# Scaled rows of a windowed attention made tile by tile in the loop, in place of all at once before it

**Profile.** The page is one execution under the profiler, slowest core; times in us unless marked ns, Lnnn a source line. Parts: engine busy times, 40 slices in busy tenths (PEclk is TensorE's granted clock), DMA queues, the critical chain, the costliest instruction groups (busy, mean ns, idle before and its releaser), DMA issues.

```text
span 869.5 us, 13631 instructions
## 1 busy us (share of the span) xinstructions
PE 618.4 (71%) x3257; PEld 316.3 (36%) x3257; DVE 816.6 (94%) x1163; ACT 790.0 (91%) x1868; POOL 185.5 (21%) x242
## 2 busy tenths in 40 slices
PE   5679999999976666667666576666667666675764
PEld 4668877877853221212112121211212122121211
DVE  6769998998987999999999999999999999999996
ACT  3777877877877999999999999999999999999997
POOL 4425445445431211010101101011010101101010
PEclk9989999999995555555555555555555555555555
DMA  6000022041524100000000000000000000000000
GB/s 176 2 1 13 17 49 43 14 64 27 57 38 86 24 1 21 12 9 21 0 21 0 21 12 9 21 0 21 9 12 12 9 21 0 21 12 9 21 0 6
DMA packets 58996, 19.84 MB, mean 23 GB/s; under 512 B 48988, under 2 KB 58593, under 8 KB 58849
## 3 DMA queue, kind: packets, MB, share of 16 engines
q1 hardware_dynamic: 58976, 19.62, 11.1%
HBM read 13.84 MB, written 5.77 MB: 23 GB/s over the span
## 4 chain that ended last, share of the span: by engine, by line
ACT 44%; issue 30%; PE 12%; DVE 10%; SPq 1%; POOL 1%; DMA 1%; ACTq 1%; DVEq 0%; POOLq 0%
ACT ps L582 29%; ACT sp L564 9%; DVE lnm L860 6%; PE ps L1215 2%; PE ps L1193 2%; PE ps L1175 2%; PE ps L1163 2%; ACT xkT L673 2%; ACT pTs L479 1%; PE ps L1208 1%; DVE yTs L732 1%; PE ps L1144 1%; ACT vs L479 1%; DVE st L704 1%; ACT parts L646 1%
## 5 line engine op out<-in xcount | busy, mean ns | idle before, releaser
L860 DVE TENSOR_REDUCE lnm<-ps 128x1024 f32 (+1 forms) x512 | 586.8, 1212 | 6.0 <-PE ps L1215 5.2
L582 ACT ACTIVATE ps<-ps,lnm 128x1024 f32<-128x1024 f32 x512 | 557.7, 1092 | 5.7 <-DVE lnm L860 1.9
L1215 PE MATMUL ps<-kst,qst 48*128 48x512 bf16 x1024 | 303.2, 602 | 175.2 <-ACT ps L582 170.0
L1215 PEld LDWEIGHTS ps<-kst,qst 48*128 48x128 bf16 x1024 | 52.2, 101 | 406.1 <-ACT ps L582 376.5
L582 ACT ACTIVATION_READ_ACCUMULATOR ps<-ps,lnm (+1 forms) x512 | 102.4, 200 | 0.0
L448 POOL TENSOR_TENSOR fT<-fT,lnm 128x32 f32<-128x32 f32 x16 | 3.9, 246 | 458.3 <-ACT ps L582 458.3
L564 ACT ACTIVATE sp<-sp,z 128x128 f32<-128x128 f32 x256 | 99.0, 394 | 1.7 <-DVE z L839 1.5
L414 POOL TENSOR_TENSOR sp<-sp,z 128x512 f32<-128x512 f32 x64 | 65.3, 1041 | 120.0 <-DVE z L848 120.0
L1317 PE MATMUL ps<-xkT 128*128 128x128 f32 x128 | 39.1, 461 | 15.6 <-ACT ps L582 15.6
L564 ACT ACTIVATION_READ_ACCUMULATOR sp<-sp,z 128x1 f32 x256 | 49.6, 194 | 0.0
L350 POOL TENSOR_TENSOR fT<-fT,cst 128x16 f32<-128x16 f32 x15 | 43.6, 2908 | 1.2
(11 more groups left out here) (161 smaller groups left out, 657.9 us busy)
## 6 DMA issues: line engine op xcount, KB each, us to landing
qst<-scr_q SPq DMA_DIRECT2D x64, 96.0 KB, 2.4
scr_k<-parts SPq DMA_DIRECT2D x16, 96.0 KB, 1.9
scr_q<-parts SPq DMA_DIRECT2D x16, 96.0 KB, 2.0
kst<-scr_k SPq DMA_DIRECT2D x3, 384.0 KB
xs<-in_L_attn_x SPq DMA_DIRECT2D x4, 256.0 KB, 3.3
biasm<-in_alibi SPq DMA_DIRECT2D x1, 1024.0 KB, 5.4
scr_q<-parts SPq DMA_DIRECT2D x16, 64.0 KB, 1.8
out<-x SPq DMA_DIRECT2D x16, 64.0 KB, 1.6
```

The lines of the kernel that those rows point to most:

```text
L582: act.activation(bank(b, 2), bank(b, 2), ACT.Exp, bias=col(lnm), accum_out=col(lz)).then_inc(l_slots, 1)
L860: dve.tensor_reduce(lnm[:, bass.ds(t, 1), i:i + 1].rearrange("p a b -> p (a b)"), bank(b, 2), AX.X, ALU.max, negate=True).then_inc(l_max, 1)
L1215: last = pe.matmul(ps[:, b + n, :], qst[rows, h, :], kst[rows, c, h, :], start=True, stop=True)
```

**Starting point.**

| | before |
|---|---|
| median of 3 runs | 870.5 us (870.34 to 870.8) |
| the profiled execution | 871.28 us, span 869.5 us |
| busy in the span: PE, DVE, ACT, POOL | 71%, 94%, 91%, 21% |
| busy in 150 to 175 us, of 25: PE, DVE, ACT, POOL | 24.21, 22.91, 20.40, 11.62 us |
| granted TensorE clock in 25 to 75 us, 75 to 225 us, 275 to 450 us | 0.93, 1.00, 0.50 |

**Reference program.**

```python
xn = layernorm(x)                                  # [1, 2048, 128]
q = rmsnorm(xn @ wq.T, q_norm_w)                   # 16 heads of 64
k = rmsnorm(xn @ wk.T, k_norm_w)                   # 4 key heads of 64
v = xn @ wv.T
scores = q @ k.T / 8 + alibi_bias                  # causal, window of 64
x = x + softmax(scores) @ v @ wo.T + ternary_ffn(xn)
xn = layernorm(x)                                  # second layer:
x = x + attention_per_head_of_8(xn) + chosen_expert_ffn(xn)
```

**Modification.** For each tile POOL multiplies the row by its two scalars (`over_rms` of POOL, into the new buffers `xsc`), TensorE transposes both products into bank 4, and ScalarE copies them into `xqk`, of which there are two buffers; tiles 0 and 1 are made in the prologue, tile t + 2 is scaled and transposed in step t and copied in step t + 1. ScalarE's scalings and its copies into `xqT` and `xkT` are gone. The transposes and copies of the last weights move from step 0 of the loop into the prologue. `scaled_T` of ScalarE stands first in a step, and the transposes of the probabilities wait for it (`xqk_ready`).

```diff
--- before.py
+++ after.py
@@ -109,8 +109,9 @@
         x1 = sb("x1", [P, T, C])
         xnT = sb("xnT", [C, S])
         xkT = sb("xkT", [C, S])
-        xqf = sb("xqf", [C, 2, S])
-        xqT, xfT = xqf[:, 0, :], xqf[:, 1, :]
+        xfT = sb("xfT", [C, S])
+        xsc = sb("xsc", [P, 2, 2, C])
+        xqk = sb("xqk", [C, 2, 2, P])
 
 
         biasm = sb("biasm", [P, 2, 8, P])
@@ -144,7 +145,6 @@
         w_nat = xn1T[:, 0:4 * C].rearrange("p (a c) -> p a c", a=4)
         xn2 = sp[:, 0]
         prod = yTs[:, 1]
-        xsc = sp[:, 1].rearrange("p (u t k) c -> p u t k c", u=2, k=2)
 
         w1e = xkT[:, 0:FF]
         w2e = xkT[:, FF:2 * FF].rearrange("p (f c) -> p f c", f=FC)
@@ -198,10 +198,10 @@
 
             for t in range(4):
                 step(t, t % 2)
-            with eng.Fori(2, T // 2) as i:
+            with eng.Fori(2, T // 2 - 1) as i:
                 for u in (0, 1):
                     step(i * 2 + u, u)
-            for t in range(T, T + lag):
+            for t in range(T - 2, T + lag):
                 step(t, t % 2)
 
         def has(t, lag=0):
@@ -383,6 +383,16 @@
                 pool.tensor_tensor(win[:, u, :], xnT[:, tok(t)], cst[:, 3:4].broadcast_to([P, P]),
                                    ALU.add).then_inc(win_ready, 1)
 
+            def over_rms(t, u):
+
+                if later(t, 1):
+                    pool.wait_ge(xscT_done, t - 1)
+                pool.tensor_tensor(xsc[:, u],
+                                   x1[:, bass.ds(t, 1), :].rearrange("p a c -> p (a c)").unsqueeze(1)
+                                   .broadcast_to([P, 2, C]),
+                                   rqk[:, bass.ds(t, 1), :].rearrange("p a k -> p (a k)").unsqueeze(2)
+                                   .broadcast_to([P, 2, C]), ALU.mult).then_inc(xsc_ready, 1)
+
             rstd_a(0)
             rstd_b(0)
             rstd_a(1)
@@ -391,11 +401,15 @@
             rms(0)
             rstd_b(2)
             rstd_a(3)
+            pool.wait_ge(rms_ready, 1)
+            over_rms(0, 0)
+            over_rms(1, 1)
             rms(1)
             rstd_b(3)
             window(0, 0)
             rms(2)
             rms(3)
+            pool.wait_ge(rms_ready, NQ)
 
             def step(t, u):
                 v = 1 - u
@@ -405,6 +419,8 @@
                     power(rstd3[:, u:u + 1], mv3[:, u, 1:2], 0, 1).then_inc(rstd_ready, 1)
                 if has(t, -1) and (not isinstance(t, int) or t + 1 < T):
                     window(t + 1, v)
+                if has(t, -2):
+                    over_rms(t + 2, u)
 
                 def normalize(h):
 
@@ -492,22 +508,11 @@
                 copy(xfT[:, c * QUART:(c + 1) * QUART], bank(7), xf_copied, scale=rowsT[:, 10:11],
                      bias=rowsT[:, 11:12])
 
-            def over_rms(c):
-
-                act.wait_ge(rms_ready, c + 1)
-                if c > 1:
-                    act.wait_ge(xscT_done, c - 1)
-                for j in range(TQ):
-                    for k in (0, 1):
-                        t = c * TQ + j
-                        last = act.activation(xsc[:, c % 2, j, k], x1[:, t, :], ACT.Identity,
-                                              scale=rqk[:, t, k:k + 1])
-                last.then_inc(xsc_ready, 1)
-
-            def over_rms_T(c):
-                act.wait_ge(xscT_done, c + 1)
-                copy(xqT[:, c * QUART:(c + 1) * QUART], bank(4), xqk_ready)
-                copy(xkT[:, c * QUART:(c + 1) * QUART], bank(5), xqk_ready)
+            def scaled_T(t, u):
+
+                act.wait_ge(xscT_done, t + 1)
+                act.wait_ge(kv_done, t - 1)
+                copy(xqk[:, u].rearrange("p k n -> p (k n)"), ps[:, 4, 0:2 * P], xqk_ready)
 
             def ffn_norm(c):
 
@@ -536,14 +541,12 @@
             copy(wkvT[:].rearrange("p a b -> p (a b)"), bank(6), act_pro)
             ffn_normed(1)
             normed(2)
-            over_rms(0)
             ffn_norm(2)
             normed(3)
-            over_rms_T(0)
+            act.wait_ge(xscT_done, 2)
+            act.activation(xqk[:].rearrange("p u k n -> p (u k n)"), bank(4), ACT.Identity).then_inc(xqk_ready, 2)
             ffn_normed(2)
             ffn_norm(3)
-            over_rms(1)
-            ffn_normed(3)
 
             def last_weights():
                 act.wait_ge(pe_pro, 5)
@@ -559,6 +562,9 @@
                 act.activation(bin_row[:, 1], bin_v[:, 1], ACT.Identity)
                 copy(bin_row[:, 2], bin_v[:, 2], act_pro)
 
+            last_weights()
+            ffn_normed(3)
+
             def exps(t, u, a, b):
                 for s in range(a, b):
                     last = act.activation(sp[:, u, s, :], sp[:, u, s, :], ACT.Exp, bias=z0[:, u, 0, s:s + 1],
@@ -591,6 +597,8 @@
                 v = 1 - u
                 early(t, T, 0)
                 early(t, T + 1, 5, 6)
+                if has(t, -1) and later(t):
+                    scaled_T(t + 1, v)
                 if has(t):
                     act.wait_ge(kv_done, t + 1)
                     if later(t, 1):
@@ -604,11 +612,6 @@
                         copy(vs[BLK:P, u, 0, :], vs[BLK:P, v, 1, :], v_copied)
                     else:
                         own.then_inc(v_copied, 1)
-                if isinstance(t, int) and t == 0:
-                    over_rms_T(1)
-                    over_rms(2)
-                    over_rms(3)
-                    over_rms_T(2)
                 if has(t, 1):
                     copy_pT(t - 1, 0)
                 early(t, T, 1)
@@ -647,9 +650,6 @@
                     copy(parts[:, u, 0, 1], ps[:, 7, 2 * P:3 * P], p1_ready, bias=binT[:, 1:2])
                 if has(t):
                     exps(t, u, 4, 8).then_inc(exp_done, 1)
-                if isinstance(t, int) and t == 0:
-                    last_weights()
-                    over_rms_T(3)
                 if has(t):
                     act.wait_ge(nmax_ready, t * 2 + 2)
                     exps(t, u, 8, 16).then_inc(exp_done, 1)
@@ -1062,15 +1062,12 @@
                                      gram[:].rearrange("p k c -> p (k c)"), start=True, stop=True)
                 last.then_inc(gx_done, 1)
 
-            def over_rms(c):
-                pe.wait_ge(xsc_ready, c + 1)
-                if c:
-                    pe.wait_ge(xqk_ready, 2 * c)
-                if c == NQ - 1:
-                    pe.wait_ge(act_pro, 5)
+            def over_rms(t, u, col=0):
+                pe.wait_ge(xsc_ready, t + 1)
+                if later(t, 2):
+                    pe.wait_ge(pTa_copied, (t - 2) * 2)
                 for k in (0, 1):
-                    for j in range(TQ):
-                        last = pe.transpose(ps[:, 4 + k, j * P:(j + 1) * P], xsc[:, c % 2, j, k], ident[:])
+                    last = pe.transpose(ps[:, 4, col + k * P:col + (k + 1) * P], xsc[:, u, k], ident[:])
                 last.then_inc(xscT_done, 1)
 
             pe.wait_ge(consts, 9)
@@ -1101,15 +1098,14 @@
             pe.wait_ge(act_pro, 3)
             gram_x(2)
             normed(3)
-            over_rms(0)
+            over_rms(0, 0)
+            over_rms(1, 1, 2 * P)
             ffn_normed(2)
-            gram_x(3)
-            ffn_normed(3)
 
             def last_weights():
 
                 pe.wait_ge(wb_in, 16 * NWB)
-                pe.wait_ge(xqk_ready, 6)
+                pe.wait_ge(xqk_ready, 2)
                 for j in range(CH):
                     last = pe.transpose(ps[:, 4 + j // 4, (j % 4) * P:(j % 4 + 1) * P], wo_nat[:, j].rearrange("p r d -> p (r d)"), ident[:])
                 last.then_inc(pe_pro, 1)
@@ -1121,6 +1117,10 @@
                                         ident[:])
                 last.then_inc(pe_pro, 1)
 
+            last_weights()
+            gram_x(3)
+            ffn_normed(3)
+
             def sums_to_partitions():
 
                 pe.wait_ge(act_pro, 7)
@@ -1136,16 +1136,17 @@
             def project(t, u):
 
                 pe.wait_ge(win_ready, t + 1)
+                pe.wait_ge(xqk_ready, t + 1)
                 if later(t):
                     pe.wait_ge(bias_added, t * 2)
 
                 qv = ps[:, 0:2, :].rearrange("p c (g b a q) -> p c g a b q", g=2, b=2, a=2)
                 for j in range(CH):
-                    last = pe.matmul(qv[:, j // 4, j % 4 // 2, j % 2], wqT[:, j, :], xqT[:, tok(t)],
+                    last = pe.matmul(qv[:, j // 4, j % 4 // 2, j % 2], wqT[:, j, :], xqk[:, u, 0, :],
                                      start=True, stop=True)
                 last.then_inc(q_done, 1)
                 for j in range(2):
-                    pe.matmul(ps[:, 2, j * P:(j + 1) * P], wkvT[:, j, :], xkT[:, tok(t)], start=True, stop=True)
+                    pe.matmul(ps[:, 2, j * P:(j + 1) * P], wkvT[:, j, :], xqk[:, u, 1, :], start=True, stop=True)
                 last = pe.matmul(ps[:, 3, 0:2 * C], win[:, u, :], wkvT[:, 2:4, :].rearrange("p a b -> p (a b)"),
                                  start=True, stop=True)
```

(7 more changed lines are left out.)

**Estimate beforehand.** The prediction took a cycle through three engines, 12.9 us a tile, to bound the tile stage. From 870.5 us it took 6 for the ramp and added 10 for the loop: 874.5 us, range 869 to 880.

**After the run.** The edit hardly moved the run time (+0.26%).

| | before | after |
|---|---|---|
| median of 8 runs | 870.4 us (869.35 to 870.8) | 872.67 us (870.84 to 874.07) |
| ratio, 95% interval | | 1.0026, 1.0015 to 1.0037 |
| the profiled execution | 871.28 us, span 869.5 us | 872.81 us, span 871.0 us |
| ScalarE at the value copy of tile 1, of tile 15 | 57.13 us, 238.03 us | 50.52 us, 240.13 us |
| mean step between the two (14 steps) | 12.92 us | 13.54 us |

The change costs 2.3 us. The value copy of a tile (L600 before, L608 after) is a good marker, because ScalarE makes it near the head of every step. By this marker the start of the loop gained 6.6 us (57.13 - 50.52) and 14 steps lost 8.7 us (189.61 - 180.90). The second layer starts 1.9 us later and is as long as it was, within 0.4 us.

What follows compares the result with a forecast made beforehand.

Steps and rivals of the forecast that it cites:

- a ramp that gains 6: Start of the kernel, through tile 0's exponentials: ending near 50.5 us instead of 57.23, a gain of about 6 us.
- a loop that loses 10: Tile loop: value products delayed by ScalarE's copy, 0.8 us a tile, about 11 us in 14 steps, less perhaps 1.
- The strongest objection: Loop and ramp: ScalarE's wait costs only 0.3 us, 4 us in all, ramp gives 7, ending at 867.5; faster 0.18.

**Why the prediction was right, and where its sum was off.**

The forecast was 4 us slower, by a ramp that gains 6 and a loop that loses 10. Measured: 2.3 us slower, 872.67 against 870.4 us (ratio 1.0026, 1.0015 to 1.0037).

**The main cause of the loss.** ScalarE's copy of the scaled rows stands first in its step, behind the last exponential, and TensorE's probability transposes wait for it because both use PSUM bank 4. So TensorE stands still for 1.1 to 1.4 us in each of twelve steps, 14.9 us in all, and the transposes, scores and value products (probabilities times values) behind it come later: 13.54 in place of 12.92 us a step, 8.7 us over 14 steps, 7.8 of it in these twelve. With the same copy moved ahead of the last eight exponentials, and all work as in the changed kernel, the wait was gone, a step took 13.00 us and the kernel 865.5 us. That is 7.15 us less than the changed kernel and 0.6% less than the kernel before (ratio 0.994, 0.9923 to 0.9956).

**That the copy comes late and nearly its whole delay shows: right.** The prediction built the step from the kernel before: copy, signal to TensorE, transposes, scores, value products, 2.67 us after the last exponential in place of 1.85, so 0.8 us more a step. In the middle of the loop it measured 2.59 and 2.54 by turns, against 1.85 and 1.90: 0.74 and 0.64 us more. A second copy in the same place lengthened the step by 0.23 of its 0.26 us.

**That TensorE's added transposes cost nothing by themselves: right.** They were counted at 0.3 us of TensorE and not added to the cycle. With the transposes made twice in the loop, the step was 13.55 us against 13.54, and the kernel took 872.4 us.

**That POOL has room for the scaling: right.** Its 0.6 us fit into POOL's idle time, and the normalisation of the probabilities that follows on POOL still waited 6.37 us for VectorE.

**The size of the loop's loss: too high.** The prediction took 14 steps at 0.8 and took 1 us off, 10 us. The mean of the 14 steps is 0.62 us, 8.7 us in all. The term that was mis-sized is the delay in the middle of the loop: there the steps lose 0.7 and 0.6 us by turns and not 0.8, since the delay from the exponentials' end to the value products is smaller in every second step. What the ends of the loop save came to 0.6 us and not 1: the last step, from tile 14's value copy to tile 15's, loses 0.31 us (13.26 against 12.95).

**The size of the ramp's gain: a little low.** The prediction let tile 0's exponentials run from 44.5 to 50.5 us; they ran from 44.09 to 50.26, and ended at 57.13 before. So the gain to the value copy of tile 1 was 6.6 us. It took off 0.5 to 1 us for the weight transposes that now stand on TensorE ahead of the last Gram product (the product behind the mean squares of the rows of q and k); that product started 0.33 us later and the first projection 0.16 us later (35.88 against 35.72), because TensorE had waited there for VectorE anyway (1.69 us before, still 0.60 now). Of the gain, the weight copies are about 2.8 us: put back into step 0 they held the exponentials for 2.76 us. The rest is ScalarE's scalings and copies of rows, by the two timelines: the exponentials start 2.05 us earlier, and a wait and two copies of 2.0 us between them are gone. No run tried that part by itself.

**The sum.** -6.6 in the ramp and +8.7 in the loop leave +2.1 us at the last tile's value copy, and the second layer carries that to the end (1.5 us in the two profiled executions, 2.3 in the medians). The ramp's term was off by 0.6 us and the loop's by 1.3, both on the side that made the forecast slower; that turned 4 into about 2.

**The strongest objection.** It said that the other engines would absorb all but the copy's own 0.3 us. In the changed kernel they do not, since the copy stands between two waits of the cycle. In the order with the copy moved ahead of the last eight exponentials they absorb even more than that: 0.08 us a step was left. The ramp gain of 7 us that it assumed was as near to the measured 6.6 as the forecast's 6.

The Trainium skill says in "Perfetto Trace Analysis", section Optimization Strategy, that a gap which repeats on the engine that should be saturated can mean that buffers in SBUF or PSUM are too few, and advises to find what the engine waits for and to let it start sooner. The trace agrees with the first only so far that the wait, 1.1 to 1.4 us a step, is for the shared bank; no run here gave the scaled rows a bank of their own. It agrees with the second: with the same buffers and an earlier copy the gap was gone.

**What to carry to other kernels.**

In a loop over several engines, follow one step from the end of its longest block round to the next; work put there, ahead of what another engine waits for, can cost more than its own length, whatever the busy shares are. A copy that frees a shared bank belongs where its input is ready and its consumer is not yet there; with the same 0.26 us of copying the step was 0.62 us longer than before the change when the copy stood at the head of ScalarE's order, and 0.08 us longer when it stood eight exponentials earlier. Test a busy engine by doubling a piece of its work: TensorE, the busiest in this loop, took two more transposes a step (0.22 us) and the step grew by 0.01 us.

**What the runs showed beside that.**

TensorE's clock differs in the ramp from one of these kernels to the next. With the weight transposes back in step 0, TensorE had been idle 2.51 us before the last Gram product, which then took 3.47 us; in the changed kernel it had been idle 0.60 us and took 1.96. The idle time just before is not enough to tell: in the changed kernel the Gram product ahead of it followed 2.99 us of idle time and took 1.97. Timeline of TensorE in the changed kernel:

```profile
26.22 1.97 PE L1060 MATMUL ps<-gram,xnT 128*128 128x256 f32 x8 [2.99 <-DVE yTs L732]
...
32.01 1.96 PE L1060 MATMUL ps<-gram,xnT 128*128 128x256 f32 x8 [0.60 <-DVE yTs L732]
```

And with the weights back, the same product:

```profile
31.94 3.47 PE L1061 MATMUL ps<-gram,xnT 128*128 128x256 f32 x8 [2.51 <-DVE yTs L733]
```

The windows view of that kernel has a mean granted clock of 0.66 from 30 to 35 us (the last column but two), where the changed kernel has 1.00. From 32 to 35 us, while the product ran, it is 0.50, the lower of the two levels (1.2 GHz of 2.4), and the product took 3.47 in place of 1.96 us:

```profile
30.00:35.00 5.00, 3.06 (x7) 2.52 (x8) 3.15 (x20) 2.01 (x5) 2.61 (x5) 0.66 0.00 0
```

The clock also differs where the loop ends and the second layer begins. From 240 to 265 us the mean granted clock was 0.90 in the changed kernel, and 1.00 with the weights back, with the copy made twice and with the transposes made twice. In these three the first exponential of the second layer came 5.6, 3.3 and 1.7 us later than in the changed kernel, but the spans are only 3.7, 1.7 and 0.0 us longer: 1.6 to 1.9 us are given back. By the tenth of these exponentials it is done (that one comes 3.4 and 1.2 us later, and 0.4 us earlier), and the trace shows where the larger part lies: the output projection of the last tile, which still runs there, takes 3.37 us in the changed kernel and 2.05 with the transposes made twice.

```profile
264.05 3.37 PE L1211 MATMUL ps<-woT,yTs 128*128 128x128 f32 x16
...
264.99 2.05 PE L1211 MATMUL ps<-woT,yTs 128*128 128x128 f32 x16
```

The mean granted clock was 0.57 while the first of them ran (264 to 267.3 us) and 1.00 while the second did (265 to 267). Why the clock was lower in one kernel than in the other was not tried. In the kernel before the same projection took 3.33 us, so the comparison of before and after is not touched by it. Differences of a microsecond or two in the total are therefore better read from the steps of the loop.
